# Second expert stage on one core: the remainders of all experts packed into six tiles of four 32-row strips

## The edit

The plan of the second layer counts each expert's tokens in whole tiles of 128 and in strips of 32. Whole tiles come first (at most 28); the rests of all experts, rounded up to strips, fill six mixed tiles of four strips (24 strips), which take places 4, 9, 14, 19, 24 and 29 among 34 tiles. A strip has its own expert, so a mixed tile multiplies with four expert matrices: in "up" each strip's 32 turned token columns are the stationary operand and the expert's 512 columns are streamed, into 32 partitions of one PSUM bank; the hidden values then lie by rows, four more transposes turn them, ScalarE keeps them, and "down" goes strip by strip, one step later than that of a whole tile. VectorE copies both matrices of each strip (2 x 128x1024) to a buffer beforehand, one strip per step. Whole tiles keep their form, with two buffers for the copied first matrix in place of one. All 34 tiles are written out, where there was a loop. The table of slots has 34 columns in place of 39 in the second layer.

```diff
@@ -31,6 +31,13 @@
 E = 8
 F0, F1 = 1024, 512
 NTILE = NT + E - 1
+STRIP = 32
+STRIPS = P // STRIP
+MIXED_AT = (4, 9, 14, 19, 24, 29)
+MIXED = len(MIXED_AT)
+PACKED = NT + 2
+FULL = PACKED - MIXED
+UNITS = MIXED * STRIPS
 CAP = T // E
...
@@ -964,8 +979,46 @@
             ch.do(eng.tensor_tensor(rank, rank, onehot, ALU.mult))
             ch.do(eng.tensor_reduce(amin, te(rank), AX.X, ALU.add))
 
+        def place_packed(eng, ch):
+            prefix_dve(eng, ch, p_pre, 3)
+            total = incl.rearrange("p (e t) -> p e t", e=E)[:, :, NT - 1]
+            ch.do(eng.tensor_scalar(cnt_i, total, float(STRIP - 1), None, ALU.add))
+            ch.put(eng.tensor_scalar(parts_i[:, 0:E], cnt_i, 7, None, ALU.arith_shift_right))
+            ch.do(eng.tensor_scalar(parts_i[:, E:], cnt_i, 5, STRIPS - 1, ALU.logical_shift_right, ALU.bitwise_and))
+            ch.do(eng.tensor_copy(parts_n, parts_i))
+            ch.put(eng.tensor_scalar(full_slots, parts_n[:, 0:E], float(P), None, ALU.mult))
+            ch.do(eng.tensor_tensor_scan(parts_incl, restart[:, NT - E:NT + E], parts_n, 0.0, ALU.mult, ALU.add))
+            ch.put(eng.tensor_tensor(te(rank), te(rank), bc_mid(full_slots, NT), ALU.subtract))
+            ch.put(eng.tensor_scalar(strips_base, parts_incl[:, E - 1:E], float(FULL), float(P), ALU.max, ALU.mult))
+            ch.put(eng.tensor_scalar(full_end, parts_incl[:, 0:E], float(P), None, ALU.mult))
+            ch.do(eng.tensor_tensor(strips_at, parts_incl[:, E:], parts_n[:, E:], ALU.subtract))
+            ch.do(eng.tensor_scalar(strips_at, strips_at, float(STRIP), strips_base, ALU.mult, ALU.add))
+            ch.do(eng.tensor_tensor(past_full, strips_at, full_end, ALU.subtract))
+            ch.do(eng.scalar_tensor_tensor(te(eqx), te(rank), 0.0, bc_mid(past_full, NT), ALU.is_ge, ALU.mult))
+            ch.do(eng.tensor_tensor(te(rank), te(rank), bc_mid(full_end, NT), ALU.add))
+            ch.do(eng.tensor_tensor(rank, rank, eqx, ALU.add))
+            ch.do(eng.tensor_tensor(rank, rank, onehot, ALU.mult))
+            ch.do(eng.tensor_reduce(amin, te(rank), AX.X, ALU.add))
+        def experts_packed(eng, ch):
+            ch.put(eng.tensor_scalar(strips_base, strips_base, -1.0 / STRIP, float(FULL * STRIPS), ALU.mult, ALU.add))
+            ch.do(eng.tensor_tensor(te(cmp_packed), bc_last(tile_no[:, 0:PACKED], E), bc_mid(parts_incl[:, 0:E], PACKED), ALU.is_ge))
+            ch.put(eng.tensor_scalar(unit_no, count[:, 0:UNITS], strips_base, None, ALU.add))
+            ch.do(eng.tensor_reduce(texp_f[:, 0:PACKED], te(cmp_packed), AX.X, ALU.add))
+            ch.put(eng.tensor_tensor(te(cmp_unit), bc_last(unit_no, E), bc_mid(parts_incl[:, E:], UNITS), ALU.is_ge))
+            ch.do(eng.tensor_scalar(tile_expert[:, 0:PACKED], texp_f[:, 0:PACKED], float(E - 1), None, ALU.min))
+            over = texp_f[:, FULL:PACKED]
+            ch.put(eng.tensor_reduce(unit_expert, te(cmp_unit), AX.X, ALU.add))
+            ch.do(eng.scalar_tensor_tensor(over, over, float(E), over, ALU.is_lt, ALU.mult))
+            by_tile = unit_expert.rearrange("p (t u) -> p t u", u=STRIPS)
+            ch.do(eng.tensor_tensor(by_tile, by_tile, bc_last(over, STRIPS), ALU.add))
+            ch.do(eng.tensor_scalar(tile_expert[:, PACKED:], unit_expert, float(E - 1), None, ALU.min))
         def invert_dve(eng, ch, layer):
...
@@ -1789,19 +1848,202 @@
                 logits(31)
 
 
-        def waits1(eng, who):
-            if who in ("vector", "tensor"):
-                eng.wait_ge(s_l1w, 32)
-        def prep1(eng, e, dst, bank):
-            return eng.activation(dst, bank[:, 0:D], ACT.Copy)
-        def gelu1(eng, e, dst, banks):
-            return eng.activation(dst, banks[0][:, :], ACT.Gelu)
-        f1_sync, f1_gpsimd, f1_tensor, f1_scalar, f1_vector = expert_stage(1, "f1", Carve(rows), Carve(x), fin_d[1], a["out"],
-                     [(NTILE - slot + DEEP - 1) // DEEP for slot in range(DEEP)], wlo[:, 0:8192].rearrange("p (e c n) -> p e c n", e=E, c=C),
-                     wlo[:, 8192:16384].rearrange("p (e f n) -> p e f n", e=E, n=D), F1 // P, prep1, gelu1, None, waits1)
+        cv = Carve(rows)
+        cx = Carve(x)
+        NF1 = F1 // P
+        xin = [cx(3 * D) for _ in range(DEEP)]
+        inT1 = [cv(D) for _ in range(2)]
+        w_now1 = [cv(C * F1).rearrange("p (c n) -> p c n", c=C) for _ in range(2)]
+        hidT1 = [cv(F1) for _ in range(2)]
+        fout1 = [cv(D) for _ in range(2)]
+        hid_rows, hidT_mixed = cv(F1), cv(F1)
+        w_up1 = wlo[:, 0:8192].rearrange("p (e c n) -> p e c n", e=E, c=C)
+        w_down1 = wlo[:, 8192:16384].rearrange("p (e f n) -> p e f n", e=E, n=D)
+        unit_up = [whi[:, i * 8192:i * 8192 + 4096].rearrange("p (u c n) -> p u c n", u=STRIPS, c=C) for i in range(2)]
+        unit_down = [whi[:, i * 8192 + 4096:(i + 1) * 8192].rearrange("p (u f n) -> p u f n", u=STRIPS, n=D) for i in range(2)]
+        g_ = {n: sem("g_" + n) for n in "tin inT w unit up act tm hT dn y sum".split()}
+        s_put = [sem(f"g_put{i}") for i in range(2)]
+        b_in1, b_up1, b_tm, b_dn1 = ps[0], (ps[1], ps[3]), ps[2], ps[5:7]
+        fetched_before = [(NTILE - slot + DEEP - 1) // DEEP for slot in range(DEEP)]
+        class Packed:
+            def __init__(self, j):
+                self.j, self.par, self.slot = j, j % 2, j % DEEP
+                self.mixed = j in MIXED_AT
+                self.nth = sum(at < j for at in MIXED_AT)
+                self.full = j - self.nth
+                self.tile = FULL + self.nth if self.mixed else self.full
+                self.strips = [slice(k * STRIP, (k + 1) * STRIP) for k in range(STRIPS)]
+        def packed_steps(step):
+            for s in range(PACKED + 3):
+                step(lambda lag: Packed(s - lag) if 0 <= s - lag < PACKED else None)
+        def fetched(eng, t):
+            eng.wait_ge(s_in[t.slot], (t.j // DEEP + 1 + fetched_before[t.slot]) * 16)
+        def f1_sync(eng):
+            eng.wait_ge(p_tok, 2)
+            for par in range(2):
+                eng.wait_ge(s_put[par], 16 * ((PACKED + 1 - par) // 2))
+        def f1_gpsimd(eng):
+            eng.wait_ge(p_tok, 2)
+            for s in range(PACKED + DEEP):
+                if s < PACKED:
+                    t = Packed(s)
+                    wait_some(eng, g_["sum"], s - DEEP + 1)
+                    eng.indirect_dma_start(xin[t.slot], None, fin_d[1], bass.IndirectOffsetOnAxis(tok_i[:, t.tile:t.tile + 1].bitcast(U32), 0),
+                                           bounds_check=T, oob_is_err=False).then_inc(s_in[t.slot], 16)
+                if s >= DEEP:
+                    t = Packed(s - DEEP)
+                    eng.wait_ge(g_["sum"], t.j + 1)
+                    eng.indirect_dma_start(a["out"], bass.IndirectOffsetOnAxis(tok_i[:, t.tile:t.tile + 1].bitcast(U32), 0), fout1[t.par], None,
+                                           bounds_check=T - 1, oob_is_err=False).then_inc(s_put[t.par], 16)
+        def f1_tensor(eng):
+            eng.wait_ge(s_l1w, 32)
+            hold_clock(eng, 25)
+            eng.wait_ge(p_tok, 2)
+            def turn_in(t):
+                fetched(eng, t)
+                wait_some(eng, g_["inT"], t.j)
+                for c in range(C):
+                    last = eng.transpose(b_in1[:, c * P:(c + 1) * P], xin[t.slot][:, c * P:(c + 1) * P], ident)
+                last.then_inc(g_["tin"], 1)
+            def up(t):
+                eng.wait_ge(g_["inT"], t.j + 1)
+                wait_some(eng, g_["act"], t.j - 1)
+                if t.mixed:
+                    eng.wait_ge(g_["unit"], 2 * STRIPS * (t.nth + 1))
+                    for c in range(C):
+                        for k, u in enumerate(t.strips):
+                            last = eng.matmul(b_up1[t.par][u, :], inT1[t.par][:, c * P + u.start:c * P + u.stop], unit_up[t.nth % 2][:, k, c, :],
+                                              start=c == 0, stop=c == C - 1)
+                else:
+                    eng.wait_ge(g_["w"], t.full + 1)
+                    for f in range(NF1):
+                        for c in range(C):
+                            last = eng.matmul(b_up1[t.par][:, f * P:(f + 1) * P], w_now1[t.full % 2][:, c, f * P:(f + 1) * P],
+                                              inT1[t.par][:, c * P:(c + 1) * P], start=c == 0, stop=c == C - 1)
+                last.then_inc(g_["up"], 1)
+            def turn_hidden(t):
+                eng.wait_ge(g_["act"], t.j + 1)
+                wait_some(eng, g_["hT"], t.nth)
+                for f in range(NF1):
+                    last = eng.transpose(b_tm[:, f * P:(f + 1) * P], hid_rows[:, f * P:(f + 1) * P], ident)
+                last.then_inc(g_["tm"], 1)
+            def down(t):
+                wait_some(eng, g_["sum"], t.j - 1)
+                if t.mixed:
+                    eng.wait_ge(g_["hT"], t.nth + 1)
+                    for f in range(NF1):
+                        for k, u in enumerate(t.strips):
```

(130 more changed lines are left out.)

## The computation

```python
def _L1_ffn_ref(x, Wg, W1, W2):            # x (8, 512, 256), W1 (8, 256, 512), W2 (8, 512, 256)
    T, E = B * S, Wg.shape[1]
    cap = max(1, T // E)
    xt = x.reshape(T, D)
    probs = jax.nn.softmax(xt @ Wg, axis=-1)
    pT = probs.T
    _, top_idx = jax.lax.top_k(pT, cap)
    sel = jnp.zeros((E, T), dtype=bool).at[jnp.arange(E)[:, None], top_idx].set(True)
    masked = jnp.where(sel, pT, -jnp.inf)
    assigned = sel.any(axis=0)
    tok2exp = jnp.where(assigned, jnp.argmax(masked, axis=0), jnp.argmax(pT, axis=0))
    weights = jnp.take_along_axis(probs, tok2exp[:, None], axis=1)[:, 0]
    out = jnp.zeros_like(xt)
    for e in range(E):
        gate = jnp.where(tok2exp == e, weights, 0.0)
        h = jax.nn.gelu(xt @ W1[e], approximate=False) @ W2[e]
        out = out + gate[:, None] * h
    return out.reshape(B, S, D)
...
x = x + gb * _L1_ffn_ref(h, L1_ffn_Wg, L1_ffn_W1, L1_ffn_W2)
```

## The kernel as it stood

| what | value |
|---|---|
| runs, us | 1014.48, 1021.42, 1022.56 (median 1021.42) |
| profiled execution, its own time / span, us | 1019.49 / 1017.5 |
| TensorE matmul (PE) busy in the span | 949.5 us (93%) |
| TensorE weight load (PEld) busy | 813.3 us (80%) |
| VectorE (DVE) busy | 684.4 us (67%) |
| ScalarE (ACT) busy | 493.9 us (49%) |
| GpSimd (POOL) busy | 331.1 us (33%) |
| mean granted TensorE clock | 0.983 of full speed |

### One profiled run, no edit

One profiled execution on the slowest core, in us unless ns is written; L12 is line 12 of the kernel. 1 busy time (PEld: TensorE's weight loads), 2 busy tenths in 40 slices (PEclk: granted clock), 3 DMA queues, 4 the chain that ended last, 5 costly groups with the idle time before them and its releaser, 6 DMA issues. The chain is left out here.

```text
span 1017.5 us, 30410 instructions
## 1 busy us (share of the span) xinstructions
PE 949.5 (93%) x11188; PEld 813.3 (80%) x11189; DVE 684.4 (67%) x1779; ACT 493.9 (49%) x1329; POOL 331.1 (33%) x298
## 2 busy tenths in 40 slices
PE   6999999998999999999999999999878879999996
PEld 3466666887999999999977788887767768999995
DVE  3577887874777777777630889898898675444442
ACT  2656565313454545445435878787663430222221
POOL 0034433612223232322120334344343002465552
PEclk9999999999999999999999999999899899999999
DMA  9874581286232222323017757777522902344440
GB/s 336 228 331 123 131 280 54 84 324 191 80 102 81 90 87 89 101 69 103 28 58 122 134 104 153 149 143 149 111 81 74 366 2 76 118 140 142 135 132 30
DMA packets 131105, 135.61 MB, mean 133 GB/s; under 512 B 74012, under 2 KB 119198, under 8 KB 128820
## 3 DMA queue, kind: packets, MB, share of 16 engines
q1 hardware_dynamic: 119764, 90.82, 32.3%
q0 software_dynamic: 11232, 43.27, 13.3%
HBM read 96.24 MB, written 44.77 MB: 139 GB/s over the span
## 5 line engine op out<-in xcount | busy, mean ns | idle before, releaser
L1151 PE MATMUL psall<-rows 128*128 128x128 f32 x1872 | 223.6, 276 | 2.0 <-DVE rows L1244 1.4
L1151 PEld LDWEIGHTS psall<-rows 128*128 128x128 f32 x1872 | 218.4, 193 | 3.7 <-ACT rows L1300 1.4
L1165 PE MATMUL psall<-whi,rows 128*128 x624 | 141.0, 379 | 0.0
L1114 POOL DMA_INDIRECT x<-ffn_rows,tok_i x78 | 84.6, 1084 | 168.7 <-DVE tok_i L999 68.9
L1244 DVE COPY rows<-wlo 128x2048 f32 (+2 forms) x78 | 74.4, 954 | 94.5 <-PE psall L1151 85.6
L1165 PEld LDWEIGHTS psall<-whi,rows 128*128 128x128 f32 x624 | 115.7, 190 | 14.1
L1119 POOL DMA_INDIRECT attn_rows<-rows,tok_i x39 | 41.7, 1069 | 183.7 <-DVE rows L1276 183.7
L280 PE MATMUL psall<-cst 128*128 128x128 f32 x718 | 94.2, 290 | 0.6 <-PEq L1392 0.6
L1511 DVE STREAM_TRANSPOSE whi<-whi 32x512 f32<-32x512 f32 x128 | 89.9, 702 | 5.9 <-POOL whi L1470 3.8
L280 PEld LDWEIGHTS psall<-cst 128*128 128x128 f32 x718 | 89.9, 204 | 1.7 <-issue 1.3
L1306 ACT ACTIVATE rows<-psall,vs 128x128 f32<-128x128 f32 x312 | 84.6, 382 | 4.5 <-PE psall L1151 2.1
(11 more groups left out here) (256 smaller groups left out, 1669.0 us busy)
## 6 DMA issues: line engine op xcount, KB each, us to landing
ffn_rows<-mod_rows SPq DMA_DIRECT2D x2, 4096.0 KB
wlo<-attn_rows SPq DMA_DIRECT2D x64, 128.0 KB, 3.3
wlo<-in_W SPq DMA_DIRECT2D x2, 4096.0 KB, 18.0
whi<-in_w SPq DMA_DIRECT2D x5, 1024.0 KB
whi<-mod_rows SPq DMA_DIRECT2D x4, 1024.0 KB, 14.0
ffn_rows<-rows SPq DMA_DIRECT2D x8, 512.0 KB
ffn_rows<-x SPq DMA_DIRECT2D x8, 512.0 KB
v_turn<-wlo SPq DMA_DIRECT2D x32, 128.0 KB, 3.4
```

The lines of the kernel that those rows point to most:

```text
L1114: eng.indirect_dma_start(xin[j % DEEP], None, src_d, bass.IndirectOffsetOnAxis(tok_i[:, j:j + 1].bitcast(U32), 0), bounds_check=T, oob_is_ ...
L1151: last = eng.matmul(b_up[t.par][f // 4][:, (f % 4) * P:(f % 4 + 1) * P], w_now[:, c, f * P:(f + 1) * P], inT[t.par][:, c * P:(c + 1) * P], ...
L1165: last = eng.matmul(b_dn[t.par][:, 0:D], hidT[t.par][:, f * P:(f + 1) * P], w_down[:, bass.ds(e, 1), f, :].rearrange("p o n -> p (o n)"), ...
```

## On the chip

The kernel needs nearly the same time, 0.35% less.

The changed kernel takes 1016.79 us (median of 20 runs, 1007.6 to 1021.95), the kernel before 1020.66 us (20 runs, 1014.43 to 1022.87): a ratio of 0.9965, 95% interval 0.9951 to 0.998. By the ratio 3.6 us were gained, where 13.2 were forecast.

What follows compares the result with a forecast made beforehand. TensorE was taken to bound the expert stage. Terms: -18.7 (tiles) + 3 (mixed form) + 2.5 (plan) - 1 (start) = -14.2 us, 1 us taken back for hitches: 1021.4 - 13.2 = 1008.2 us, between 1001 and 1019.

Steps and rivals of the forecast that it cites:

- Five tiles fewer, 3.74 us each, 18.7 us: Second expert stage: five of 39 tiles go, each 3.74 us of TensorE on the path to the end, -18.7 us.
- Four strips of 32 columns run at the same time: Mixed tiles' "up" and "down" on TensorE: strips overlap as in the second attention, 14.8/4 = 3.7 us a tile.
- 1074 us was feared: Strongest way to a slower kernel: strips don't overlap, each mixed tile costs 11 us more, 66 us together; slower at all: 0.10.
- A mixed tile costs half a microsecond more than a whole one: Expert stage on TensorE: four more transposes, about 0.5 us for each of six mixed tiles, +3 us.
- hitches of all kinds: Whole kernel: 1 us taken back from the summed gain of 14.2 us, leaving 13.2 us.
- VectorE stays under TensorE's step, closely: Expert stage: eight copies of 0.695 us per mixed tile, 5.6 us over four steps, stay under TensorE's step with other work.
- The start gains 1 us from two weight buffers: Start of the expert stage: two weight buffers may take about 1 us of waits out, -1 us.
- Code written out may cost waits for instructions: Written-out tiles: a wait for instructions here and there, with no size of its own.
- The plan costs 2.5 us more: Second layer's plan: some ten more small operations in a chain, less shorter tables, about +2.5 us.

## Looking back

### Why the prediction was wrong

The forecast was a gain of 13.2 us; 3.6 us came (ratio 0.9965, interval 0.9951 to 0.998). The main cause is outside the expert stage: the change's longer plan on VectorE, 1.8 us more, outlasted the filler matmuls that keep TensorE busy beside it and left TensorE idle for 0.92 us. 2.2 us after that gap its granted clock fell from 2.4 to 1.2 GHz, for 13.6 us. With 40 in place of 34 fillers the gap is closed, the clock stays, and the changed kernel takes 0.9881 of the kernel before (0.986 to 0.9902), a gain of about 12.1 us. And the kernel before, given nothing but 1.8 us of spare VectorE work at that place, takes 1.0064 (1.0027 to 1.0101), its mean clock lowered in seven of ten executions. The time lies inside the stated range of 1001 to 1019 us, but that is the width of the range: nothing in the forecast stood for a fall of the clock.

Point by point:

- **Five tiles fewer, 3.74 us each, 18.7 us: right.** Whole tiles still follow each other after 3.73 us, for example first transposes at 876.26 and 879.99 us.
- **Four strips of 32 columns run at the same time, also with 512 and 256 streamed columns: right.** Had they run one after another, 1074 us was feared. The strips' 96 wide instructions take 0.120 us each, full-width ones 0.453 us, 3.8 times as much. The Trainium skill, "TensorE: Matmul & The Clock Gate", section "Measured speedup vs the span model", gives 2.38 times for three column strips with 512 columns; this trace agrees that such strips overlap, and four of them came out near four times.
- **A mixed tile costs half a microsecond more than a whole one: too small by half.** Five tiles, one of them mixed, take 903.42 - 883.73 = 19.69 us without a wait for copies; less four whole ones, 14.94, the mixed one costs 4.75 us, 1.0 more than a whole one: six of them 6.1 us in place of 3. The four transposes take 0.43 us (889.73 to 890.16 us). The rest is about 0.1 us at each of four changes between strips and full width, where the next product begins a little late, and some 0.1 us in each of the two strip products. The forecast had no term for the changes of form. (It had taken 1 us back for hitches of all kinds, which covers a third of the 3 us missed.)
- **VectorE stays under TensorE's step, closely: nearly right.** TensorE waited twice for the strips' copies, 1.11 and 0.98 us. VectorE itself had waited 11.7 us in the stage for scatters that had not landed, with two buffers for finished rows. With 40 fillers and four such buffers VectorE's waits and the one of TensorE that was left with two, 0.57 us, were gone, and the time was no different (0.9894 against 0.9881 of the kernel before).
- **The start gains 1 us from two weight buffers: it gained 0.3 us.** From the first turned tile to the turning of the fourth it took 7.79 us before and 7.52 us after. The first tiles still wait for ScalarE (0.56 us at 872.50 us), which no weight buffer changes.
- **Code written out may cost waits for instructions: none seen.** All idle time of TensorE in the changed stage ended with a copy of VectorE or ScalarE.
- **The plan costs 2.5 us more: this step failed.** The VectorE chain to the first table did get longer by only 1.8 us, and it was priced as if nothing hung on it but its own length. But the fillers beside it were counted out for the old chain: 34 fillers take 7.75 us. The forecast has no word on what TensorE does meanwhile. The way from the counts' first matmul to the first turned tile grew from 22.93 to 29.79 us, by 6.9; with the clock held it grew by 1.7 us (to 24.65 us), less than the 2.5 forecast. So 5.1 us of this stretch are the fallen clock: the slot table's matmuls took 12.58 us in place of 8.13, and the fillers behind them held up the first tile. By the timed runs closing the gap is worth 8.6 us.

With the clock held, the traces give 168.8 us from the counts to the end, where the kernel before has 180.6: -11.8 us, close to the forecast -13.2. It is made up of -18.7 for the tiles, +6.1 for the mixed form, +0.6 for the wait for copies, +1.7 for the plan, -0.9 at the end, -0.3 for the start and -0.3 that nothing here accounts for. That it comes so close is partly luck: the mixed form's missing 3 us were offset by the cheaper plan, the end and the 1 us taken back for hitches.

What stays open is when a gap of this size lets the clock fall. By the mean clock of each execution, a gap of 1.07 us with the longer plan did so in five of nine (changed kernel with a slot table of 78 columns) and seven of ten (kernel before, longer plan); 0.92 us with the changed kernel's narrower table of 68 columns in 19 of 20. A gap of 1.03 us with the old plan and eight fillers fewer, which lies about 1.8 us nearer to the counts' matmuls, did not in the traced execution, and the ratio was 0.9992 (0.9972 to 1.0012). What decides between them, the distance from the idle 1.97 us ahead of the counts or where in the run the gap falls, wasn't separated. That the narrower table raises the odds is a count of 19 of 20 against 5 of 9 from separate sets of runs, and no more than that.

### What to carry to other kernels

Filler matmuls that hold TensorE's clock are timed to the chain beside them: whoever makes that chain longer has to count them again, and price it by what follows if they run out, not by its own length. Here 1.8 us on VectorE cost 8.6 us more than itself, and six more filler matmuls took that back: 1.34 us on an engine that was to stand idle for 0.92 us, so that the table's matmuls began 0.26 us later than with the gap (10.37 against 10.11 us after the counts). Packed strips are worth their place when a form already in the trace shows that they overlap; add about 0.1 us for each change between strips and full width, and the copies and transposes that they need.

### What was not expected of the hardware

The granted clock fell after a gap of only 0.92 us between 7.75 us of matmuls without a gap and the slot table's matmuls, with one more idle stretch of 1.97 us ahead of both. It took until 864.9 us to come back, though TensorE had no idle time from 851.3 us on. The Trainium skill, "TensorE: Matmul & The Clock Gate", section "What's actually happening", says that the clock knows two levels, half and full; every stretch here agrees, with 0.50 or 1.00 and values between them only where a stretch holds both. It says as well that the default is the throttled state and that activity lifts it. Here the clock did come back while TensorE was busy, but only after 13.6 us in which no idle time of TensorE is recorded.

By their mean clocks the same program fell into it in some executions and not in others: the median was 1008.4 us (four executions) against 1016.34 us (five) for the changed kernel with the wider slot table, and 1019.49 (three) against 1029.06 us (seven) for the kernel before with the longer plan. Such a kernel needs its executions listed with their granted clock; the first kernel's median over all nine, 1014.78 us, tells of neither kind.
